# GpSimd decays the first block's carried state one chunk ahead, VectorE only adds the chunk's own part

## The diff under test

The product of `state` and the chunk's decay moves from VectorE into a new function on GpSimd. It is issued one slot before `carry_state`, behind GpSimd's other work of that slot, and writes a tile of its own, `shrunk`. VectorE then waits for it and adds the bank. The tile `dtt` loses its own memory and lies in the first half of `xs[2]`, so that the new tile fits.

```diff
-        dtt = sb("dtt", [P, HALF])
...
+        dtt = xs[XM - 1][:, 0:HALF]
...
+        shrunk = sb("shrunk", [NS, DI])
...
+        shrunk_ready = sig("shrunk_ready", NCH - 2)
...
+            def shrink_state(n, c):
+
+                pool.wait_ge(state_ready.sem, state_ready.at(n, c))
+                nc.gpsimd.tensor_tensor(shrunk[:, :].rearrange("p (h d) -> p h d", d=HD),
+                                        state[0:NS, :].rearrange("p (h d) -> p h d", d=HD),
+                                        bc(cexp[0:NS, 1, c, :].unsqueeze(2), [NS, NH, HD]), ALU.mult).then_inc(shrunk_ready.sem, 1)
+
...
                     if c < NCH - 1:
                         scaled_x(n, c)
+                c = chunk_at(s, 2)
+                if 1 <= c < NCH - 1:
+                    shrink_state(n, c)
...
-            def carry_state(n, c, step):
-
-                sv = state[0:NS, :].rearrange("p (h d) -> p h d", d=HD)
+            def carry_state(n, c):
+
                 dve.wait_ge(state_ps.sem, state_ps.at(n, c + 1))
                 if c == 0:
                     nc.vector.tensor_copy(state[0:NS, :], bank[B_STATE][0:NS, 0:DI]).then_inc(state_ready.sem, 1)
                     return
-                step(nc.vector.tensor_tensor(sv, sv, bc(cexp[0:NS, 1, c, :].unsqueeze(2), [NS, NH, HD]), ALU.mult))
-                nc.vector.tensor_tensor(state[0:NS, :], state[0:NS, :], bank[B_STATE][0:NS, 0:DI], ALU.add).then_inc(state_ready.sem, 1)
+                dve.wait_ge(shrunk_ready.sem, shrunk_ready.at(n, c))
+                nc.vector.tensor_tensor(state[0:NS, :], shrunk[:, :], bank[B_STATE][0:NS, 0:DI], ALU.add).then_inc(state_ready.sem, 1)
...
-DVE_STEPS = 35
+DVE_STEPS = 29
```

More of the change, by code:

```diff
@@ L1186, in first_block_soon @@
                 if 0 <= c < NCH - 1:
-                    carry_state(n, c, step)
+                    carry_state(n, c)
                 c = chunk_at(s, 7)
```

## What the kernel has to compute

```python
# first block, per image: chunks of 128 tokens
dA_cs = jnp.cumsum(dA, axis=2)
states = jnp.einsum('bcjhn,bcjh,bcjhp->bchpn', Bh, decay_to_end * dtc, xc)   # a chunk's own part
chunk_decay = jnp.exp(dA_cs[:, :, -1, :])
def step(carry, inp):
    st, dec = inp
    new = carry * dec[:, :, None, None] + st
    return (new, carry)
_, prevs = jax.lax.scan(step, init, (states, chunk_decay))
y_inter = jnp.einsum('bcihn,bcih,bchpn->bcihp', Ch, jnp.exp(dA_cs), prevs)
...
# second block, per image: h = exp(d_t*A)*h + (d_t*x_t)*b_t ;  y_t = sum over n of h*c_t
x = x + first(_gn(x))
x = x + second(_gn(x))
```

## Where the time went without the edit

| | value |
|---|---|
| time, median of 3 runs | 3258.23 us (3257.82 to 3263.6) |
| the profiled execution's own time | 3254.59 us |
| its span | 3252.9 us |
| busy DVE | 2718.1 us, 84% |
| busy PE | 2584.7 us, 79% |
| busy ACT | 1938.4 us, 60% |
| busy POOL | 1850.6 us, 57% |
| the decay of `state` on DVE, L1115 | 96 times, median 535 ns |
| the add of the chunk's part, L1116 | 96 times, median 541 ns |
| `xw` on POOL, L741, 128x384 with the same kind of broadcast | 112 times, 825 / 1869 / 2820 ns (least, median, most) |
| `hc` on POOL, L782 | 768 times, mean 1576 ns |
| DVE busy from 1660 to 1680 us | 19.37 of 20 us |
| PE busy from 1660 to 1680 us | 18.24 of 20 us |
| POOL busy from 1660 to 1680 us | 13.96 of 20 us |

### Its profile

One profiled execution on the slowest core, in us unless ns is written; L12 is line 12 of the kernel. 1 busy time (PEld: TensorE's weight loads), 2 busy tenths in 40 slices (PEclk: granted clock), 3 DMA queues, 4 the chain that ended last, 5 costly groups with the idle time before them and its releaser, 6 DMA issues. The chain is left out here.

```text
span 3252.9 us, 56149 instructions
## 1 busy us (share of the span) xinstructions
PE 2584.7 (79%) x20064; PEld 1399.1 (43%) x20064; DVE 2718.1 (84%) x4350; ACT 1938.4 (60%) x4169; POOL 1850.6 (57%) x1620
## 2 busy tenths in 40 slices
PE   2778888887888888888888888888788888878843
PEld 1444535354353534436253443635345363544500
DVE  1358979889898988989888898988889888888987
ACT  1647575574747557475764757566475755747442
POOL 2116556565656656566565656556565655656576
PEclk9989989898989989899998988989898998989866
DMA  1123141421414133141423315142331514224131
GB/s 35 44 67 106 50 143 56 132 90 68 121 56 143 56 122 100 51 138 56 131 68 113 95 54 142 44 141 76 96 99 50 159 40 136 86 76 119 40 115 55
DMA packets 107375, 290.30 MB, mean 89 GB/s; under 512 B 26604, under 2 KB 28248, under 8 KB 107096
## 3 DMA queue, kind: packets, MB, share of 16 engines
q1 hardware_dynamic: 107096, 286.70, 29.4%
HBM read 181.83 MB, written 39.85 MB: 68 GB/s over the span
## 5 line engine op out<-in xcount | busy, mean ns | idle before, releaser
L782 POOL TENSOR_TENSOR hc<-hst,bcrep 128x512 f32<-128x512 f32 x768 | 1210.6, 1576 | 726.5 <-DVE hst L1286 706.8
L1273 DVE TENSOR_TENSOR wr<-durep,bcrep 128x512 f32<-128x512 f32 x768 | 514.4, 670 | 5.4 <-DMA bcrep<-bc_rows 5.4
L1286 DVE TENSOR_TENSOR_SCAN hst<-dec,wr 128x512 f32<-128x512 f32 x320 | 494.2, 1544 | 29.5 <-ACT dec L993 17.3
L993 ACT ACTIVATE bank<-durep,aneg 128x512 f32<-128x512 f32 x304 | 209.3, 689 | 451.0 <-DVE hst L1286 400.6
L877 ACT ACTIVATE ssd<-bank,dtx 128x128 f32<-128x128 f32 x1536 | 439.1, 387 | 14.2 <-PE bank L1340 13.7
L993 ACT ACTIVATE dec<-durep,aneg 128x512 f32<-128x512 f32 x464 | 332.5, 729 | 148.1 <-DVE hst L1286 110.0
L1340 PE MATMUL bank<-xna,wt0a 128*128 128x128 f32 (+2 forms) x1024 | 336.2, 423 | 106.3 <-ACT stage L865 54.4
L1286 DVE TENSOR_TENSOR_SCAN hst<-bank,carry,wr 128x512 f32<-128x512 f32 x240 | 307.3, 1280 | 9.3 <-issue 0.4
L1340 PE MATMUL bank<-ssd,wcv 64*32 64x512 f32 (+1 forms) x6144 | 314.7, 553 | 0.0
L1420 PE MATMUL bank<-ident,csum 128*128 128x128 f32 x1536 | 252.4, 289 | 53.9 <-ACT ssd L877 47.7
L1157 DVE TENSOR_TENSOR ssd<-ssd,bank 128x1536 f32<-128x1536 f32 x128 | 224.4, 1753 | 81.7 <-PE bank L1340 59.0
(11 more groups left out here) (194 smaller groups left out, 4739.0 us busy)
## 6 DMA issues: line engine op xcount, KB each, us to landing
durep<-scratch SPq DMA_DIRECT2D x192, 512.0 KB, 3.8
bcrep<-bc_rows SPq DMA_DIRECT2D x128, 512.0 KB, 4.5
ssd<-stage SPq DMA_DIRECT2D x384, 140.4 KB, 2.9
ssd<-bcst SPq DMA_DIRECT2D x128, 74.4 KB, 2.1
xa<-in_x_dram SPq DMA_DIRECT2D x16, 512.0 KB, 3.7
scratch<-u SPq DMA_DIRECT2D x32, 256.0 KB, 2.1
scratch<-delta SPq DMA_DIRECT2D x32, 256.0 KB, 2.5
out_dram<-x1a SPq DMA_DIRECT2D x16, 512.0 KB, 5.0
```

The lines of the kernel that those rows point to most:

```text
L782: nc.gpsimd.tensor_tensor(hc[:, i % CRING, :], hst[:, i % HRING, :], bcrep[:, g, 1, :], ALU.mult).then_inc(hc_ready.sem, 1)
L993: nc.scalar.activation(decay_of(i), durep[:, j % SLOTS_DU, 0, :], ACT.Exp, scale=aneg1[:, g * NB + k:g * NB + k + 1]).then_inc(decay_ready ...
L1273: nc.vector.tensor_tensor(wr[:, i % WRING, :], durep[:, j % SLOTS_DU, 1, :], bcrep[:, g, 0, :], ALU.mult).then_inc(w_made.sem, 1)
L1286: nc.vector.tensor_tensor_scan(hst[:, i % HRING, :], decay_of(i), wr[:, i % WRING, :], carry[:, g:g + 1] if hf else 0.0, ALU.mult, ALU.add ...
```

## On the chip

New time over old: 1.0122, so slower.

The changed kernel took 3298.69 us (median of 4 runs, 3295.22 to 3299.45) against 3258.03 us for the kernel before: a ratio of 1.0122, 95% interval 1.0106 to 1.0139, or about 41 us more. The forecast of 3224 us missed by 75 us, and to the other side.

What follows compares the result with a forecast made beforehand. The prediction took VectorE to set the pace in the first block's chunks (busy 19.37 of 20 us), with TensorE close behind. From 3258.2 us it took 38 us of gain and added 4 us: 3224 us, range 3203 to 3250.

Steps and rivals of the forecast that it cites:

- VectorE sheds 56 us directly on its own path: In the state updates: one VectorE operation fewer in each of 96, at 0.58 us each, 56 us in all.
- 38 us of it arrive: At the 66 updates where TensorE stands waiting for the state: 0.58 us gained each, 38 us; nothing counted for the other 30.
- GpSimd has room for the product: In a first-block chunk: GpSimd idles 2.48 us after the product with C, and each new product costs 1 to 2 us.
- the product is done in time: GpSimd's product, placed ahead of the product with C, is done some 2 us before VectorE asks for it.
- 4 us on the product: Taken off the gain: in some chunks the reciprocal root or scaled x comes a few tenths late, 4 us.
- The way to the other side that was named: GpSimd's products delay reciprocal root and chain by over a microsecond through memory hold-ups: about 3290 us; slower overall given 0.09.
- the small tile's new home costs nothing: The small tile's move to other memory lengthens no path; no time was counted for it.

## Review

### Why the prediction was wrong

The main cause: VectorE's decay of the carried state, 0.57 us with the gap behind it, stood between the variance that VectorE hands to GpSimd and VectorE's next scan. In that gap GpSimd makes two tiny results, the reciprocal root and then the bias `lmr`. Without the decay the scan starts 0.13 us behind GpSimd's second one in place of 0.49 us, and that one is held out until the scan and the product behind it are over: its median went from 0.19 to 1.97 us, and ScalarE, TensorE and VectorE again stand behind it. With VectorE's decay left out alone, and nothing put on GpSimd, the kernel took 3286.9 us against 3256.6 us: 30 of the 41 us that the change cost. With `lmr` left out of both kernels, the same removal brought the time from 3258.0 down to 3214.2 us.

Point by point:

- That VectorE sheds 56 us directly on its own path, and that 38 us of it arrive: this is the step that failed. The size was sound: with `lmr` left out the removal gave 44 us, and TensorE's wait for the finished state fell from 68.3 to 26.5 us. That wait fell in the changed kernel too, from 68.2 to 21.9 us, but TensorE's wait for ScalarE's exponentials rose from 47.7 to 99.0 us and VectorE's from 20.5 to 57.7 us. What was missed is that the place of an instruction is worth something too. The timeline of before had it: `lmr` began 0.49 us before the scan, and the decay with its gap took 0.57 us. The forecast asked who waits for the state, and not who uses the gap in which VectorE runs the decay.
- TensorE's clock, which the forecast left out, made the loss larger. In the changed kernel, between the scans of units 26 and 30 of an image's 48, the granted clock was 0.92 in 6 of 11 images and 1.00 in all of them before; two images of the changed kernel that differ in this took 21.56 and 20.51 us, the kernel before 19.72 us. With the decay left out alone it was 0.92 in 10 of 11 images. By that difference (21.46 us on average against 20.54 us at the full clock, 16 images) some 15 of the 30 us would have come by way of the clock, which is an estimate. Between units 20 and 26 the clock was 1.00 with and without the decay, so the loss of 1.56 us an image there has no part of it; with `lmr` left out the removal gave back 0.61 us an image there instead.
- That GpSimd has room for the product, with 2.48 us of idle time, and that the product is done in time: both held. It took 1.14 us at the mean and VectorE never stood waiting for it; with the product added and VectorE's decay kept, the third to fifth update of an image cost nothing (31.12 us between the scans of units 20 and 26, as before). But a free engine isn't enough, since the product also keeps VectorE out while it runs. The forecast put 4 us on the product, an amount that no row gave. Added to a kernel without VectorE's decay, it cost some 10 us. With both decays in the kernel it was 88 us, most of it at the first and the last update of an image (4.6 of 6.0 us an image), where VectorE's product behind the scan, which makes the next scan's input (`wr`), took 2.48 us in place of 0.66. Cut to a twelfth of its size the product cost nothing (3260.5 us).
- The two don't add up. Starting from the kernel before, the removal costs 30 us and the product then some 10 more, to the 41 of the whole change. Starting with the product, which costs 88 us while VectorE keeps its decay (3344.5 us), the removal gives 47 of them back. Both moves shift the engines against each other, and the shift decides which instruction gets caught: `wr` was stretched twice an image with both decays in, and once in the changed kernel. The 10 us are a balance as well: in the stretch of the first two updates the product adds 2.2 us an image to the kernel without the decay (22.91 against 20.68 us), some 36 us in all, and the other stretches are shorter. So the shares of 30 and 10 us hold for this order alone.
- The way to the other side that was named, at 3290 us, was near in size, and right in that GpSimd and VectorE hold each other up and that the chain through ScalarE and TensorE is late by over a microsecond. It blamed the product for the late chain. It was the removal: the chain was just as late with no product at all (`lmr` 1.97 us at the median in both).
- That the small tile's new home costs nothing held: the kernel with the product cut small has that new home, and the time of before.

The Trainium skill states in "SBUF — State Buffer", section "Who interferes with whom", that a VectorE instruction with two inputs in SBUF contends with a GpSimd instruction that reads SBUF; its section "Summary: rules for kernel authors" adds that the second one to issue waits until the first is done. The trace agrees in kind: `lmr`, 0.19 us long, took 1.97 us beside a scan. It differs in length: the loser waited for two instructions of the other engine (a scan of 1.21 us and a product of 0.65 us), and not for one. By the starts in the profile it differs in order too: `lmr` begins 0.13 us ahead of the scan and is the one that waits. The measurement decides here: to start first by so little was no protection.

### What to carry to other kernels

Before an instruction is taken off the critical engine, look at what the other engines do while it runs: where two engines hold each other up at the memory, a harmless instruction between a hand-over and a long scan can be what lets a 0.19 us result through. Price work that goes to such a neighbour by what it keeps the critical engine from, not by the neighbour's idle time, and look for it at the first and last round of a loop, where the phases differ. A quick test of a "free" removal is to leave the work out altogether: if that isn't faster, as here (3286.9 against 3256.6 us), the loss lies in the removal, and the gap has to be mended before a new place for the work can pay.

### What the runs showed of the hardware

- A GpSimd product on one column, 0.19 us when undisturbed, lasted 1.98 us when it started 0.13 us before VectorE's scan of 1.21 us, and did not get in between the scan and the `wr` of 0.65 us that follows with no gap: 1701.51 + 1.98 = 1703.49, and `wr` ends at 1702.78 + 0.65 = 1703.43. The other way round, `wr` was held through the rest of GpSimd's product and the whole `hc` behind it: 1661.14 + 2.48 = 1663.62, and `hc` ends at 1661.81 + 1.26 = 1663.07, which leaves 0.55 us for `wr` itself.
- With VectorE's two short residual adds moved from behind the scan to ahead of it, in the changed kernel, `lmr` began 0.54 us before the scan and 0.14 us before the first add, and yet lasted 2.37 to 2.44 us at three of the four updates of an image that have those adds there, up to the end of `wr` (1737.94 + 2.38 = 1740.32, and 1739.61 + 0.65 = 1740.26); in the kernel before, 0.49 us ahead of the scan was enough. Whether the adds, which have their SBUF input second and the bank first, keep GpSimd out like the scan, or the scan claims the memory ahead of its start when short instructions precede it, wasn't tested and stays open.
- TensorE's granted clock between units 26 and 30 was 1.00 in all 11 images of the kernel before, of the kernel with both decays and GpSimd's cut to a twelfth, and of the two without `lmr`. It was 0.92 in 6 of 11 images of the changed kernel, in 10 with the decay left out alone, in 11 with both decays and in 9 with the residual adds moved. Each of these four has `lmr` or `wr` held up in or ahead of that stretch. TensorE's busy time there was 18.10 us at 0.92 and 16.72 us at 1.00 for the same 152 matmuls, and VectorE's was nearly the same (19.24 and 19.14 us).
